# Decoder layer with a mixture of experts: GpSimd makes four of the eight W1 rests in place of VectorE

## Chip, core and metric

The kernel runs on one core of one Trainium2 chip. Times are device microseconds (us) of one execution. TensorE does the matrix products into PSUM; VectorE, ScalarE and GpSimd do the elementwise work in SBUF (GpSimd does not touch PSUM here); SyncE issues most DMAs and GpSimd issues the indirect ones. In the profile they are PE (PEld for its weight loads), DVE, ACT, POOL and SP.

## What is computed

A decoder layer over 8 sequences of 512 tokens with 256 features: linear attention, residual and layer norm; causal cross attention with 16 heads, residual and layer norm; then a mixture of experts, residual and layer norm. Only the last part is touched by the change:

```python
gout = xt @ Wg.T                        # xt: 4096 x 256, 8 experts
topv, topi = top_k(gout, 2)
w = softmax(topv); comb = scatter of w into 8 columns
g = einsum('th,efh->etf', xt, W1) + b1  # W1: 8 x 512 x 256
v = einsum('th,efh->etf', xt, W2) + b2
h = silu(g) * v
out = sum over the experts of (h @ W3.T + b3) * comb
```

## The kernel before

**Stages.** Eight rounds of attention (one per sequence) fill the first two thirds. An epilogue finishes the last sequence. The routing then sorts the 8192 pairs of token and expert into 71 tiles of 128 rows, each for one expert. The tile loop gathers a tile's rows, runs both up products, the gate and the down product, and adds the rows back by an indirect DMA. Last, the mix normalises all rows.

**Two parts of a weight.** TensorE multiplies the experts' up weights in a rounded form. To keep precision each weight is held as a rounded high part and a rest (weight minus high part), and each product is run three times: high by high, high by rest, rest by high (`up`, L773). `w1H` and `w1L` hold high part and rest of W1, `w2H` and `w2L` those of W2. An expert takes 1024 columns of each. ScalarE makes the high parts of W1 (`round_w1`, L929, event `r_w1h`). VectorE makes the rests of W1 (`w1_rest`, L1304 to L1308, event `r_w1l`): a subtraction with both inputs in SBUF. The rests of W2 come another way: TensorE subtracts by identity matrices into PSUM (`w2_rest`, L723, two halves per expert) and ScalarE copies them out (`rest_w2`, L937, event `r_w2l`).

**Order of the routing.** Each engine runs its own list in the order written. VectorE: the rests of W1 for experts 0 to 3, the last logits, the best two of the last sequence, a chain of small dependent steps with counts and prefix sums (L1342 to L1385; `done` makes each wait for the one before), then eight blocks of one-hot tables (L1401, L1402, L1404), each of which TensorE turns into part of the list (L756). When all eight are in, VectorE makes the gather list (L1408 to L1412, event `r_gat`), the expert table (L1414 to L1418, event `r_tab`) and then the rests for experts 4 to 7 (L1419, L1420). ScalarE rounds W1 for experts 4, 5, 6 and 7 while VectorE is in the small steps. TensorE does `w2_rest` for experts 6 and 7 after the eight list products. GpSimd waits in all this for `r_gat` (L1606) and then issues the first four gathers (L1589).

**The first tile.** TensorE waits at L803 to L806 for the expert table, the third weight, all eight rests of W1 and all sixteen halves of the rests of W2, and in `tokensT` (L767) for the gathered rows. It transposes them, ScalarE rounds them (L985), VectorE makes their rest (L1445), and the up products start (L777). The bias rows of a tile are loaded by SyncE after `r_tab` (L475, L476).

Of the kernel before, what the change touches and what calls it, by code (L numbers as in the profile page):

```python
# [19 lines left out]
F32 = mybir.dt.float32  # L20
# [5 lines left out]
ALU = mybir.AluOpType  # L26
# [7 lines left out]
DC = DIM // P  # L34
# [6 lines left out]
NE, FF, TOPK = 8, 512, 2  # L41
# [145 lines left out]
def decoder_kernel(nc, x, xT, cT, Wq, Wk, Wv, Wp, bq, bk, bv, bp, WQ, WK, WV, WO, bQ, bK, bV, bO,  # L187
# [4 lines left out]
    with ExitStack() as ctx:  # L192
        def sb(name, shape, dt=F32):
            return ctx.enter_context(nc.sbuf_tensor(name, shape, dt))

        def sem(name):
            return ctx.enter_context(nc.semaphore(name))
# [13 lines left out]
        w1H = sb("w1H", [P, NE * DC * FF], F32R)  # L211
# [12 lines left out]
        w1L, w2L = (sb(name, [P, NE * DC * FF], F32R) for name in ("w1L", "w2L"))  # L224
# [4 lines left out]
        def view(stage, *shape, dt=F32):  # L229
            n = int(np.prod(shape)) * (4 if dt in (F32, F32R, U32, I32) else 2 if dt == BF16 else 1) // 4  # L230
            a = used[stage]
            used[stage] += n
            assert used[stage] <= ARENA, used
            v = arena[:, a:a + n]
            if dt != F32:
                v = v.bitcast(dt)
            if len(shape) > 1:
                names = "abc"[:len(shape)]
                v = v.rearrange(f"p ({' '.join(names)}) -> p {' '.join(names)}",
                                **dict(zip(names[1:], shape[1:])))  # L240
            return v
# [39 lines left out]
        w1_raw, w2_raw = view(1, NE * DC * FF), view(1, NE * DC * FF)  # L281
# [51 lines left out]
        r_w1h, r_w1l, r_w2h, r_w2l = sem("w1_rounded"), sem("w1_rest"), sem("w2_rounded"), sem("w2_rest")  # L333
# [164 lines left out]
        def _(pe):  # L498
# [236 lines left out]
            for _, job, k in epilogue().table:  # L735
                if (job, k) == ("x2T", 0):
                    pe.wait_ge(s_negI, 1)
                    pe.wait_ge(d_z, at(NB, PAIRS, 0))
                    w2_rest(0)
                    w2_rest(1)  # L740
                product(epilogue(), job, k)
# [89 lines left out]
        def _(act):  # L831
# [118 lines left out]
            for _, job, k in epilogue().table:  # L950
                read(epilogue(), job, k)
# [63 lines left out]
        def _(ve):  # L1015
# [288 lines left out]
            def w1_rest(e):  # L1304

                part = slice(e * DC * FF, (e + 1) * DC * FF)
                ve.wait_ge(r_w1h, e + 1)
                V.tensor_tensor(w1L[:, part], w1_raw[:, part], w1H[:, part].bitcast(F32), ALU.subtract).then_inc(r_w1l, 1)  # L1308
# [3 lines left out]
            for _, job, k in r.table:  # L1312
                if job == "gate":
                    for e in range(NE // 2):
                        w1_rest(e)
                read(r, job, k)
                if job == "wo":
                    out_stats(r, k)
                    if k < TT - 1:
                        n = (ROWTILES - TT) // (TT - 1) + 1  # L1320
                        best_two(k * n, min((k + 1) * n, ROWTILES - TT))
                    if k == TT - 1:
                        out_mean_var(r)
                        V.tensor_copy(iota_m, cst[:, C_IOTA:C_IOTA + P].unsqueeze(2).to_broadcast([P, P, 2])).then_inc(r_iota, 1)
                        V.tensor_copy(rowtile_b, cst[:, C_CODE:C_CODE + ROWTILES]).then_inc(r_iota, 1)
                        x2_rows(r, 0)
                        x2_rows(r, 1)
# [88 lines left out]
            done(V.tensor_reduce(expert_f, past, AX_X, ALU.add))  # L1416
            done(V.tensor_scalar(expert_f, expert_f, float(NE - 1), None, ALU.min))
            V.tensor_copy(expert[:, :], expert_f).then_inc(r_tab, 1)  # L1418
            for e in range(NE // 2, NE):  # L1419
                w1_rest(e)  # L1420

            def gate_places():
                done(V.tensor_scalar(part_i, code_i, 1, None, ALU.bitwise_and))
# [83 lines left out]
        def _(po):  # L1507
            G = nc.gpsimd
# [94 lines left out]
                po.wait_ge(m_pick, s + 1)  # L1603


            po.wait_ge(r_gat, 1)  # L1606
            po.wait_ge(s_x2out, 32 * NB)
            po.wait_ge(s_sum, 16)
# [49 lines left out]
```

## Time and profile before

| | us |
|---|---|
| median of 3 runs | 1435.85 |
| their range | 1431.54 to 1437.91 |
| the profiled execution, whole | 1434.71 |
| its span, first to last instruction | 1432.9 |
| TensorE busy | 1284.4 (90%) |
| VectorE busy | 985.5 (69%) |
| ScalarE busy | 724.8 (51%) |
| GpSimd busy | 578.7 (40%) |

The share of busy time is a mean over stages with different limits. The view that follows the chain of work back from the last instruction tells which engine set the end at each moment; the timeline tells what each engine did beside it. Between 940 us and 1016 us of the span the chain runs through the epilogue and the routing, and from there through the tile loop.

### The profile page before, as it was taken

The numbers are of one execution on the slowest core, as the hardware profiler recorded it, in microseconds if no ns is written. First come the engines' busy times: TensorE is split into PE (matmuls) and PEld (weight loads), VectorE is DVE, ScalarE is ACT, GpSimd is POOL, SyncE is SP. The second block draws the span as 40 slices with busy tenths as digits, with TensorE's granted clock in tenths as the row PEclk, the third lists the DMA queues.
The fourth block names the chain that finished last, engine by engine and source line by source line (L and its number), as shares of the span: only waits on it lengthen the run. The fifth ranks groups of instructions, "written<-read, shape, count | busy, mean of one in ns | idle before, by whom it ended". The sixth has DMA issues, their size and how long they took to land.

```text
span 1432.9 us, 27224 instructions
## 1 busy us (share of the span) xinstructions
PE 1284.4 (90%) x8124; PEld 923.9 (64%) x8200; DVE 985.5 (69%) x3237; ACT 724.8 (51%) x1899; POOL 578.7 (40%) x838
## 2 busy tenths in 40 slices
PE   5798899899899899899989989987899999999990
PEld 4465676576576576576557646555688888888870
DVE  5788678767767767767866876758655555555554
ACT  2466656656746656656665664656322222222224
POOL 0235426425424523533542542420344454454434
PEclk9699999999999999999999999998899999999995
DMA  7000000000000001000000000056477776766757
GB/s 253 17 16 1 30 31 16 31 30 16 31 22 25 31 1 45 1 31 31 16 30 31 16 2 30 1 220 192 106 149 148 149 150 150 148 151 149 149 117 242
DMA packets 75755, 107.67 MB, mean 75 GB/s; under 512 B 12800, under 2 KB 40960, under 8 KB 75488
## 3 DMA queue, kind: packets, MB, share of 16 engines
q1 hardware_dynamic: 61984, 87.25, 21.7%
q0 software_dynamic: 13632, 18.69, 7.6%
q8 instruction: 72, 1.18, 0.3%
q14 instruction: 67, 0.55, 0.1%
HBM read 83.87 MB, written 22.05 MB: 74 GB/s over the span
## 4 chain that ended last, share of the span: by engine, by line
PE 67%; DVE 15%; ACT 9%; issue 6%; DMA 2%; POOL 0%; SPq 0%; DVEq 0%; ACTq 0%; POOLq 0%
PE PS L777 14%; PE PS L679 10%; PE PS L799 9%; PE PS L663 7%; PE PS L590 6%; ACT arena L871 5%; PE PS L653 4%; DVE arena L1124 4%; PE PS L516 4%; ACT w2H L847 2%; PE PS L579 2%; PE PS L791 2%; PE PS L542 2%; DVE w1H L1133 2%; PE PS L508 1%
## 5 line engine op out<-in xcount | busy, mean ns | idle before, releaser
L1564 POOL TENSOR_SCALAR arena<-arena 128x512 f32<-128x512 f32 (+3 forms) x512 | 276.7, 545 | 420.6 <-DVE arena L1129 417.5
L871 ACT ACTIVATE arena<-arena 128x512 f32<-128x512 f32 (+3 forms) x512 | 285.6, 559 | 173.0 <-DVE arena L1124 169.1
L1124 DVE CUSTOM_DVE_ANT_0 arena<-PS,cst 128x512 f32<-128x512 f32 (+3 forms) x512 | 243.2, 476 | 10.3 <-PE PS L653 9.9
L663 PE MATMUL PS<-cst,arena 128*128 128x128 f32 x1280 | 225.4, 288 | 20.3 <-ACT arena L895 9.0
L663 PEld LDWEIGHTS PS<-cst,arena 128*128 128x128 f32 x1280 | 141.9, 143 | 102.6 <-issue 47.6
L653 PE MATMUL PS<-w2H 64*128 64x512 f32 (+3 forms) x1536 | 191.2, 355 | 15.6 <-DVE arena L1124 13.5
L1598 POOL DMA_INDIRECT sum_rows<-arena,scatter_l x71 | 112.5, 1585 | 183.1 <-DVE arena L1465 115.5
L993 ACT ACTIVATE hT<-PS 128x512 f32<-128x512 f32 x71 | 42.4, 598 | 276.0 <-PE PS L791 276.0
L653 PEld LDWEIGHTS PS<-w2H 64*128 64x128 f32 x1536 | 116.7, 189 | 82.0 <-DVE arena L1124 52.3
L679 PE MATMUL PS<-arena 128*64 128x512 f32 (+3 forms) x1024 | 158.1, 450 | 10.1 <-DVE w2H L1035 7.6
L895 ACT ACTIVATE arena<-PS 128x512 f32<-128x512 f32 (+3 forms) x256 | 110.0, 430 | 109.5 <-PE PS L663 109.4
L799 PE MATMUL PS<-arena,hT 128*128 x568 | 141.1, 391 | 0.9 <-ACT hT L993 0.9
L1035 DVE SCALAR_TENSOR_TENSOR w2H<-PS,arena,w2H 128x512 fp32r<-128x512 f32 x128 | 95.7, 748 | 58.5 <-ACT w2H L847 56.6
L679 PEld LDWEIGHTS PS<-arena 128*64 128x64 f32 x1024 | 74.8, 139 | 91.1 <-issue 79.2
L1149 DVE COPY arena<-PS 128x512 f32<-128x512 f32 (+3 forms) x256 | 124.4, 486 | 11.4 <-PE PS L663 11.3
L799 PEld LDWEIGHTS PS<-arena,hT 128*128 128x128 f32 x568 | 102.1, 189 | 34.8 <-issue 23.7
L590 PE MATMUL PS<-w2H,w1H 128*128 128x256 f32 x768 | 100.6, 288 | 1.5 <-issue 1.5
L590 PEld LDWEIGHTS PS<-w2H,w1H 128*128 128x128 f32 x768 | 94.9, 191 | 3.7 <-issue 1.7
L871 ACT ACTIVATION_READ_ACCUMULATOR arena<-arena 128x1 f32 x512 | 96.7, 189 | 0.0
L1589 POOL DMA_INDIRECT arena<-x_rows,gather_l x71 | 72.3, 1019 | 58.7 <-DVE gather_l L1412 33.6
L1047 DVE TENSOR_TENSOR arena<-PS,arena 128x512 f32<-128x512 f32 x64 | 44.1, 691 | 70.1 <-PE PS L579 69.5
L1450 DVE TENSOR_TENSOR arena<-PS,arena 128x512 f32<-128x512 f32 x71 | 49.1, 692 | 60.2 <-PE PS L777 60.1
(175 smaller groups left out, 2207.4 us busy)
## 6 DMA issues: line engine op xcount, KB each, us to landing
arena<-in_b SPq DMA_DIRECT2D x142, 256.0 KB, 4.6
arena<-in_xT SPq DMA_DIRECT2D x8, 512.0 KB, 3.6
arena<-in_cT SPq DMA_DIRECT2D x8, 512.0 KB, 5.2
arena<-in_x SPq DMA_DIRECT2D x8, 512.0 KB, 3.9
x_rows<-arena SPq DMA_DIRECT2D x8, 512.0 KB, 3.5
sum_rows<-arena SPq DMA_DIRECT2D x8, 512.0 KB, 4.7
arena<-in_W1T SPq DMA_DIRECT2D x1, 4096.0 KB, 24.1
arena<-in_W3T SPq DMA_DIRECT2D x1, 4096.0 KB, 16.4
```

Of the source, the lines that this page charges most:

```text
L590: last = mm(B7[:, 0:DIM], z_part[:, p, t * P:(t + 1) * P], w_part[:, p, :], start=p == 0 and n == 0, stop=p == PAIRS - 1 and n == 2)
L653: last = mm(banks[e][:, 0:n], q_part[half, p % 2, t * P:(t + 1) * P], k_part[half, p % 2, 0:n], start=n_part == 0, stop=n_part == 2)
L663: last = nc.tensor.transpose(PS[:, 4 + e, j * P:(j + 1) * P], prob[:, u % BUFS, j * P:(j + 1) * P], ident)
L679: last = mm(PS[e * HD:(e + 1) * HD, 6, j * P:SEQ], V_s[:, p % 2, j, e * HD:(e + 1) * HD], PT[2 * (p % 2) + e][:, j, j * P:SEQ], start=j == ...
L777: last = mm(PS[:, bank + h, :], x_part[:, h, k * P:(k + 1) * P], w_part[:, k * FF:(k + 1) * FF], start=k == 0 and n == 0, stop=k == DC - 1 ...
L799: last = mm(PS[:, 6, 0:DIM], hT[:, f * P:(f + 1) * P], w_e[:, f * DIM:(f + 1) * DIM], start=f == 0, stop=f == FC - 1)
L871: A(prob[:, b, 0:n], prob[:, b, 0:n], ACT.Exp, bias=smin[:, b:b + 1], scale=-1.0, accum_out=ssum[:, b:b + 1]).then_inc(a_e, 1)
L895: A(PT[2 * (p % 2)][:, 0:t + 1, t * P:(t + 1) * P], PS[:, 4, 0:(t + 1) * P].rearrange("p (a b) -> p a b", b=P), ACT.Copy).then_inc(a_t, 1)
L1124: V.tensor_tensor_reduce(prob[:, b, 0:n], PS[:, score_bank(r, u), 0:n], cst[:, C_MASK + SEQ - n:C_MASK + SEQ], 1.0, 3.0 * FAR, ALU.add, AL ...
L1149: V.tensor_copy(PT[2 * (p % 2) + 1][:, 0:t + 1, t * P:(t + 1) * P], PS[:, 5, 0:(t + 1) * P].rearrange("p (a b) -> p a b", b=P)).then_inc(d ...
L1564: G.tensor_scalar(prob[:, b, 0:n], prob[:, b, 0:n], sinv[:, b:b + 1], 1.0, ALU.mult, ALU.mult).then_inc(g_n, 1)
L1598: G.indirect_dma_start(out=sum_d, out_offset=bass.IndirectOffsetOnAxis(ap=scatter_l[:, s:s + 1], axis=0), in_=yo[:, h, :], in_offset=None, ...
```

## The change

The four subtractions for experts 4 to 7 are taken from VectorE's list, where they stood behind the expert table, and put into GpSimd's list ahead of its wait for the gather list. Each of them now waits for ScalarE's rounding of its expert. They count on the same event, and TensorE's wait for eight of them is unchanged.

```diff
@@ -1416,8 +1416,6 @@
             done(V.tensor_reduce(expert_f, past, AX_X, ALU.add))
             done(V.tensor_scalar(expert_f, expert_f, float(NE - 1), None, ALU.min))
             V.tensor_copy(expert[:, :], expert_f).then_inc(r_tab, 1)
-            for e in range(NE // 2, NE):
-                w1_rest(e)
 
             def gate_places():
                 done(V.tensor_scalar(part_i, code_i, 1, None, ALU.bitwise_and))
@@ -1603,6 +1601,11 @@
                 po.wait_ge(m_pick, s + 1)
 
 
+            for e in range(NE // 2, NE):
+                part = slice(e * DC * FF, (e + 1) * DC * FF)
+                po.wait_ge(r_w1h, e + 1)
+                G.tensor_tensor(w1L[:, part], w1_raw[:, part], w1H[:, part].bitcast(F32), ALU.subtract).then_inc(r_w1l, 1)
+
             po.wait_ge(r_gat, 1)
             po.wait_ge(s_x2out, 32 * NB)
             po.wait_ge(s_sum, 16)
```

## Rows read from the trace of the kernel before

**Rows 1.** Chain of work that ended last: start us, length us, work; around the first tile.
```profile
1010.99 4.55 DVE w1L L1308 x4
...
1015.74 0.42 PE PS L770 x2
...
1017.23 2.92 PE PS L777 x6
...
1024.77 0.66 PE PS L791 x4
```

**Rows 2.** Timeline: start, length us, engine, line, operation, [idle before]; three engines near 1010 us.
```profile
1012.20 0.60 ACT L940 ACTIVATE w2L<-PS 128x512 fp32r<-128x512 f32 x1 [0.50 <-PE PS L732]
...
1009.29 1.46 POOL L1589 DMA_INDIRECT arena<-x_rows,gather_l  x1 [33.62 <-DVE gather_l L1412]
1011.06 1.91 POOL L1589 DMA_INDIRECT arena<-x_rows,gather_l  x1 [0.30 <-issue]
...
1012.42 0.38 SPq L476 DMA_DIRECT2D arena<-in_b  x1
```

**Rows 3.** DMA issues at 1009.0 to 1010.9 and 1010.9 to 1013: last number, us to landing.
```profile
arena<-x_rows,gather_l POOLq DMA_INDIRECT x1, 3.2
...
arena<-in_b SPq DMA_DIRECT2D x2, 256.0 KB, 4.4
```

**Rows 4.** Timeline of ScalarE: the high parts of W1, experts 4 and 5, then 7.
```profile
990.27 1.99 ACT L931 ACTIVATE w1H<-arena 128x1024 fp32r<-128x1024 f32 x2
...
995.01 1.08 ACT L931 ACTIVATE w1H<-arena 128x1024 fp32r<-128x1024 f32 x1
```

**Rows 5.** Groups by line and shape on GpSimd: busy us, mean ns | idle before.
```profile
L1564 POOL TENSOR_SCALAR arena<-arena 128x256 f32<-128x256 f32 x128 | 60.9, 480 | 111.6 <-DVE arena L1129 110.2
L1564 POOL TENSOR_SCALAR arena<-arena 128x128 f32<-128x128 f32 x128 | 47.6, 372 | 79.8 <-DVE arena L1129 79.2
L1549 POOL TENSOR_TENSOR arena<-arena 128x256 f32<-128x256 f32 x32 | 23.4, 731 | 37.3 <-DVE arena L1129 37.3
```

**Rows 6.** One line, all its instructions: min/median/max ns, first and last start.
```profile
L1066 DVE SCALAR_TENSOR_TENSOR arena<-arena x16: 680/688/1150, 20.3 to 802.2; 128x512 f32<-128x512 f32 x16
```

**Rows 7.** Timelines of VectorE and GpSimd, 100 to 103 us, in a round.
```profile
100.21 1.15 DVE L1066 SCALAR_TENSOR_TENSOR arena<-arena 128x512 f32<-128x512 f32 x1
...
101.36 0.67 DVE L1047 TENSOR_TENSOR arena<-PS,arena 128x512 f32<-128x512 f32 x1
...
100.09 0.73 POOL L1549 TENSOR_TENSOR arena<-arena 128x256 f32<-128x256 f32 x1
100.79 1.02 POOL L1564 TENSOR_SCALAR arena<-arena 128x384 f32<-128x384 f32 x1
101.79 0.73 POOL L1549 TENSOR_TENSOR arena<-arena 128x256 f32<-128x256 f32 x1
102.50 0.58 POOL L1564 TENSOR_SCALAR arena<-arena 128x384 f32<-128x384 f32 x1
```

**Rows 8.** Timeline of VectorE in the small steps of the routing, 991 to 996 us.
```profile
991.57 0.42 DVE L1374 TENSOR_TENSOR arena<-arena,PS 128x256 f32<-128x256 f32 x1
...
992.47 0.42 DVE L1376 TENSOR_TENSOR arena<-arena 128x256 f32<-128x256 f32 x1
992.93 0.43 DVE L1378 TENSOR_TENSOR arena<-arena 128x256 f32<-128x256 f32 x1
993.39 0.42 DVE L1379 TENSOR_REDUCE arena<-arena 128x32 f32<-128x256 f32 x1
...
994.76 0.20 DVE L1381 CAST arena<-arena 128x64 int32<-128x64 f32 x1
```

**Rows 9.** Timeline of TensorE: a pair of W2 rest products near 986 and 1008 us.
```profile
985.52 1.91 PE L731 MATMUL PS<-arena,cst 128*128 128x512 f32 x2
...
1007.59 1.06 PE L731 MATMUL PS<-arena,cst 128*128 128x512 f32 x2
```

**Rows 10.** A stretch: busy us and count of each engine, PEclk (granted), DMA share, GB/s.
```profile
1016.20:1023.00 6.80, 5.77 (x15) 4.51 (x16) 3.27 (x15) 2.66 (x4) 2.15 (x3) 0.53 0.62 156
```

## Prediction

> **What bounds the kernel now.** I read the chain of waits first, around the place of the edit. VectorE's four rests of W1 stand on it with 4.55 us, from 1010.99 to 1015.53; TensorE's first transposes follow at 1015.74 and the up products at 1017.23 [rows 1]. So the four subtractions do set the start of the tile loop. Ahead of them the chain is VectorE's small steps and one-hot tables, each waiting for the one before; a microsecond added there is a microsecond on the end. Behind them the chain is TensorE, tile after tile. The second view is the timeline of the other engines at that moment, for what would be late next. The third is GpSimd's timeline: it waits 33.62 us for the gather list [rows 2], so it has the time for the moved work. The fourth is the question on which the sum turns: what GpSimd and VectorE do to each other when both read SBUF. The routing has no such pair, so I looked for it in the attention rounds.
>
> **Removed from VectorE: 4.55 us on the chain.** What is late next decides how much of it comes back. Of TensorE's waits ahead of the first tile, the last copy of the W2 rests ends at 1012.20 + 0.60 = 1012.80 [rows 2]. The first gather is issued at 1009.29 [rows 2] and lands after 3.2 us, at 1012.5 [rows 3]. The loads of the third weight are long in. So the first transposes can start at about 1013.0 in place of 1015.74: 2.7 us are won, not 4.55, as long as the list is ready when it is now.
>
> **Added to GpSimd: four subtractions of 1024 columns.** The trace has none of this size there. The nearest row is the two-input operation of 256 columns, 731 ns [rows 5]. Its price without any fixed share gives the upper bound, 4 x 0.731 = 2.92 us each. The fixed share can be read from the one-input operation: 372 ns at 128 columns and 480 at 256, so 108 ns per 128 columns and 0.26 us at none [rows 5]. With that, 0.26 + 4 x (0.731 - 0.26) = 2.13 us each. I take 2.13, since two shapes of the same engine show that fixed share, and keep 2.92 as the other end. Together 8.5 us (bound 11.7).
>
> The Trainium skill, GPSIMD Engine Reference, section Performance versus the Vector engine, gives 4497 ns for a two-input add of 2048 columns; halved, an estimate of 2.25 us. By it the sum below would be some 0.5 us higher. No run here shows it yet.
>
> **When they run.** ScalarE rounds experts 4 and 5 in two operations that take 1.99 us from 990.27, so the first is done at about 991.3; the last is done at 995.01 + 1.08 = 996.1 [rows 4]. Each of GpSimd's waits for `r_w1h` therefore ends before or as the operation before it ends, and by 2.13 us each they would be done by about 1000 without any disturbance, 1002.9 at 2.92 us. Both are ahead of the first gather (1009.29) [rows 2], so behind these waits nothing is delayed: the gathers, which are next in GpSimd's list, find an idle engine. No DMA moves. TensorE's wait for eight rests ends early.
>
> **What they do to VectorE.** Here the change costs. In a round VectorE started a two-input operation with both inputs in SBUF at 100.21, while GpSimd was in one of its own from 100.09 to 100.82. VectorE's took 1.15 us [rows 7], against a median of 0.688 [rows 6]: 0.46 longer, most of what was left of GpSimd's. GpSimd's next, from 100.79, took 1.02 us where the same shape took 0.58 at 102.50 [rows 7]: it waited until VectorE's was over. Yet at 101.36 VectorE ran an operation with one input in PSUM for 0.67 us, and GpSimd's 0.73 beside it is its usual length [rows 5, 7]. So an operation of GpSimd and one of VectorE that reads two SBUF tensors exclude each other whole, and one that reads PSUM passes.
>
> Replayed in the small steps: GpSimd starts at about 991.4 and holds until 993.5. VectorE's two steps with an input in PSUM (from 991.57 on) pass. L1376, due at 992.47 [rows 8], waits until 993.5: 1.1 us. GpSimd's second goes in behind it, from 993.9 to 996.1, and L1378 waits for it: 2.1 us. The third goes in behind that. The reduction L1379 (0.42 us, one input) [rows 8] I let pass, so the second L1378 waits 1.7 us. The fourth goes in behind it, the second L1379 passes, and L1381 or what follows it waits 1.7 us. That is 1.1 + 2.1 + 1.7 + 1.7 = 6.6 us; from the other side 8.5 less what passes beside it (1.1 at the start, twice 0.43), so 6.5. I take 6.5. At 2.92 us an operation it is 11.7 - 2.0 = 9.7. If the five small casts and shifts L1381 to L1385 pass as well, it is 1.1 less, 5.4. If nothing excludes anything, it is nil; a gain is excluded, since VectorE's steps lose no wait. After some 1001 us GpSimd is done and the tables run as now.
>
> The Trainium skill, SBUF — State Buffer, section Who interferes with whom, states this as a rule: the second read port of VectorE is GpSimd's own, taken as an exclusive lock, by a VectorE operation with two SBUF inputs against a GpSimd one that reads. The pair at 100 us agrees (0.46 us). The page goes further than the rows: it lets reductions pass, and makes the bf16 two-input tables contend too; no row here shows that.
>
> **Sum.** The list, the table, the W2 rests of experts 6 and 7 (queued on TensorE behind the list products) and the gathers all come 6.5 us later. The first tile starts 2.7 us sooner after them. Net +3.8 us, on the profiled execution 1434.71 + 3.8 = 1438.5. Its median is 1.1 above that execution, so the median to expect is 1435.85 + 3.8 = 1439.65, say 1439.6.
>
> **Two terms of the clock, kept for the range.** From 1016.20 to 1023.00 the granted clock is 0.53 on average, the lower of its two levels (1.2 GHz) in most of it [rows 10], after TensorE had stood idle for 3.6 us; the first tile has its six up products in 2.92 us. In the changed kernel that idle time is 0.9 us. If the clock stays up, TensorE is sooner through, but the tile's bias rows, issued at 1012.42 [rows 2] and landed 4.4 us later at 1016.8 [rows 3], then hold VectorE: bias 0.7, gate table and silu 1.9, gate product 0.75, so the next transposes at 1020.2 in place of 1024.77 [rows 1]. That is 4.55 us in all, 1.8 beyond the 2.7. Against it, TensorE waits longer for the list, and its four pairs of W2 rest products behind the list may meet the lower level: the two products of L731 take 1.91 us there and 1.06 at the upper one [rows 9], and a whole pair some 2.1 against 1.1. Four pairs would cost 4.2 us. I give neither the upper hand.
>
> **Rivals.**
> *Nothing contends here (gain).* The rounds show the exclusion for 256 to 512 columns; GpSimd might hold the port only piece by piece in a long operation, or VectorE slip between. Then the gain stands alone: -2.7 us (1433.2), with the clock -4.5 (1431.3). For it speaks only that the pair is not in the routing's trace. Chance 0.2.
> *The W2 rests run at the lower clock (slower).* Place: TensorE's four pairs after the list; price 4.2 us on top of 3.8, so +8.0 (1443.9). It decides once TensorE's products after the list take 1.9 us instead of 1.06. For it: it stands idle for some 7 us more before the list products. Against: the pairs at 1007.59 ran at the upper level right after the list products [rows 9]. Chance 0.12.
> *The long operation has no fixed share (slower).* 2.92 us each, delay 9.7, net +7.0 (1442.9). Chance 0.1.
> *GpSimd gets no turn.* If VectorE's back-to-back operations keep it out until the tables are over, just ahead of TensorE's products at 1007.59 [rows 9], its 8.5 us end at 1016.1, the gathers start there and the first lands 3.2 us later: first tile at 1019.5, +3.8, the forecast's time by another way (1439.6). Against it: GpSimd's wait at 100.79 ended after one operation of VectorE [rows 7]. Chance 0.03.
> *Forecast:* whole exclusion at about 2.1 us each, +1.5 to +5. Chance 0.55.
>
> **Range and chances.** 0.5% is 7.2 us, about what a measurement of this kernel can tell from no change. The likeliest case gives 1437 to 1441. Down to 1432 most of the gain rival is in; up to 1444 both slower ones. The gain can't reach 7.2 us by any sum here, so faster is 0.03, for scatter. Slower is 0.13: the clock rival is 0.8 beyond the bound, the price rival just short of it. The same: 0.84.
>
> **What would show it.** Right: in the changed kernel four GpSimd operations of about 2.1 us from 991.4 on; L1376, L1378 and L1381 of VectorE with 1 to 2.5 us in place of 0.2 to 0.4, L1374 and L1379 unchanged; the gather list at about 1015.5; the first transposes at about 1019.5, right behind the last W2 rest. Wrong: VectorE's steps at their old lengths and a first tile at 1013; or the tables L1401 to L1404 stretched instead, which would mean that GpSimd came later or took longer. The forecast is wrong in sign if the list isn't delayed by more than 2.7 us.

## The result

| | before | changed |
|---|---|---|
| median of 14 runs, us | 1432.03 | 1437.81 |
| range, us | 1429.43 to 1437.91 | 1434.53 to 1442.98 |
| ratio, 95% interval | | 1.0038 (1.0026 to 1.0050) |
| span of the profiled execution, us | 1432.9 | 1432.7 |
| GpSimd busy, us | 578.7 | 586.9 |

The change costs 5.4 us (0.38%, by the interval 3.7 to 7.2). That lies under the 0.5% (7.2 us) that the prediction took for "the same", with a chance of 0.84, and the interval ends at that bound. The two profiled spans are equal all the same. The changed kernel's profiled execution came to the routing 5.4 us earlier: its first L1366 started at 984.96 against 990.36 before. That this is as much as the change costs is chance. Nothing of the change runs until then. The lead grew round by round. One and the same operation of ScalarE (L884) started at 836.92 before and at 832.80 in the changed kernel, and had waited 2.57 us for TensorE's L679 in the one and 1.03 in the other. At the next such place, between 955 and 960 us, TensorE had the upper clock in the changed kernel's execution. The stretch view of the changed kernel (length, busy us and count of PE, PEld, DVE, ACT, POOL, granted clock, DMA share, GB/s):

```profile
955.00:960.00 5.00, 4.91 (x41) 4.94 (x42) 1.62 (x14) 3.05 (x4) 0.00 (x0) 1.00 1.04 386
```

and of before, where the granted clock is 0.66 on average (each execution is at another point of its work there, since the one is ahead):

```profile
955.00:960.00 5.00, 4.01 (x16) 1.69 (x16) 0.22 (x2) 0.70 (x2) 0.00 (x0) 0.66 1.04 387
```

So two profiles can't be compared by their spans here, only from a common point on. I take VectorE's first copy of L1366 (the start of the prefix sums in the small steps) as that point, and the first tile's hidden transposes (L791) as the end; behind them both kernels take 5.3 us per tile. The stage between the two, in one profile of each kernel, cut at what each piece waits for:

| us | small steps, to first L1401 | tables and list, to L1408 | to end of last W2 rest | to first transposes | to hidden transposes | sum |
|---|---|---|---|---|---|---|
| before | 5.55 | 11.88 | 5.01 | 2.94 | 9.03 | 34.41 |
| changed | 13.09 | 12.25 | 6.68 | 0.25 | 6.57 | 38.84 |
| difference | +7.54 | +0.37 | +1.67 | -2.69 | -2.46 | +4.43 |

Five numbers tell the change: a large cost in the small steps, two small costs that come with the lower clock, and two gains.

**The cost.** GpSimd's four in the changed kernel (min/median/max ns, first and last start), then VectorE's timeline beside them:

```profile
L1607 POOL TENSOR_TENSOR w1L<-arena,w1H x4: 2343/2358/2399, 985.4 to 992.4; 128x1024 fp32r<-128x1024 f32 x4
```

```profile
985.49 2.35 DVE L1366 COPY arena<-arena 128x4 f32<-128x4 f32 x1
987.76 0.15 DVE L1367 TENSOR_TENSOR arena<-arena 128x4 f32<-128x4 f32 x1
987.94 2.24 DVE L1371 TENSOR_TENSOR arena<-arena 128x8 f32<-128x8 f32 x1
990.21 2.27 DVE L1372 TENSOR_SCALAR arena<-arena 128x8 f32<-128x8 f32 x1
992.52 0.42 DVE L1374 TENSOR_TENSOR arena<-arena,PS 128x256 f32<-128x256 f32 x1
992.98 0.42 DVE L1375 TENSOR_TENSOR arena<-arena,PS 128x256 f32<-128x256 f32 x1
993.43 1.61 DVE L1376 TENSOR_TENSOR arena<-arena 128x256 f32<-128x256 f32 x1
```

Four VectorE steps, of which three work on 4 or 8 columns, take 1.6 to 2.35 us in place of 0.17 to 0.42. Each sat out one GpSimd operation. Their excess is 2.18 + 2.07 + 2.10 + 1.19 = 7.54 us, the whole difference of the first column. The two steps that read PSUM kept their 0.42, with the fourth GpSimd operation (992.4 to 994.8) beside them.

**The gains and the clock.** The chain of waits of the changed kernel (start, length us, work), against [rows 1, 9]:

```profile
1009.13 1.13 PE PS L756 x8
1010.26 1.80 PE PS L731 x2
...
1014.16 0.86 PE PS L731 x2
...
1016.38 0.61 ACT w2L L940
1016.99 0.24 issue
1017.23 0.42 PE PS L770 x2
...
1018.73 1.65 PE PS L777 x6
...
1021.03 1.28 ACT L989
1022.33 0.64 ACT arena L989
...
1022.99 0.76 DVE arena L1456
...
1023.80 0.66 PE PS L791 x4
```

VectorE's rests are off the chain. The first transposes follow the last W2 rest by 0.25 us. The first two products of L731 run at the lower clock (1.80 against 0.86 further down), the next two in part (1.44), and the first tile at the upper one (1.65 for six up products against 2.92). The stretch view of the changed kernel has both levels in the column after POOL:

```profile
1008.00:1013.50 5.50, 5.28 (x22) 3.34 (x20) 3.94 (x12) 1.38 (x2) 1.46 (x1) 0.50 0.00 0
1016.20:1023.00 6.80, 4.83 (x22) 3.62 (x22) 3.91 (x17) 3.28 (x5) 2.71 (x3) 1.00 0.83 198
```

### The profile page after: what moved, and what is told of

Read it like the earlier page. It is cut to its first block, busy times and chain, and to the rows that moved or that the text cites. A ratio compares the mean times of both kernels' runs of the same rounds, so it can differ in the third digit from the quotient of the medians.

```text
span 1432.7 us, 27224 instructions
## 1 busy us (share of the span) xinstructions
PE 1278.1 (89%) x8124; PEld 920.5 (64%) x8200; DVE 988.2 (69%) x3233; ACT 724.9 (51%) x1899; POOL 586.9 (41%) x842
## 4 chain that ended last, share of the span: by engine, by line
PE 65%; DVE 16%; ACT 10%; issue 7%; DMA 2%; POOL 0%; SPq 0%; DVEq 0%; ACTq 0%; POOLq 0%
PE PS L777 14%; PE PS L679 10%; PE PS L799 9%; PE PS L663 6%; PE PS L590 6%; ACT arena L871 5%; PE PS L653 4%; DVE arena L1124 4%; ACT w2H L847 2%; PE PS L579 2%; PE PS L516 2%; PE PS L791 2%; PE PS L542 2%; PE PS L508 1%; DVE w1H L1133 1%
## 5 line engine op out<-in xcount | busy, mean ns | idle before, releaser
L679 PE MATMUL PS<-arena 128*64 128x512 f32 (+3 forms) x1024 | 154.3, 442 | 8.9 <-DVE w2H L1035 7.6
L679 PEld LDWEIGHTS PS<-arena 128*64 128x64 f32 x1024 | 73.6, 137 | 87.2 <-issue 75.6
L847 ACT ACTIVATE w2H<-PS,arena 128x512 fp32r<-128x512 f32 x128 | 85.7, 670 | 5.7 <-PE PS L559 4.2
```

Source lines behind the costliest of these rows:

```text
L679: last = mm(PS[e * HD:(e + 1) * HD, 6, j * P:SEQ], V_s[:, p % 2, j, e * HD:(e + 1) * HD], PT[2 * (p % 2) + e][:, j, j * P:SEQ], start=j == ...
L847: A(high[:, k % 2, :], B6, ACT.Identity, bias=bias[:, k:k + 1]).then_inc(a_h, 1)
```

## Experiments

Ratios are against runs of the kernel before on the same chip; us are worked out from the ratio and before's median there. All stages by the cuts of the table above:

| kernel | steps | tables | W2 rests | to transposes | first tile | stage | to before | whole, us (95%) |
|---|---|---|---|---|---|---|---|---|
| before | 5.55 | 11.88 | 5.01 | 2.94 | 9.03 | 34.41 | | |
| changed | 13.09 | 12.25 | 6.68 | 0.25 | 6.57 | 38.84 | +4.4 | +5.4 (3.7 to 7.2) |
| cost_alone | 12.68 | 12.31 | 5.68 | 2.21 | 8.96 | 41.84 | +7.4 | +6.5 (4.2 to 8.7) |
| gain_alone | 5.56 | 11.88 | 5.01 | 0.25 | 7.97 | 30.67 | -3.7 | -2.6 (-4.9 to -0.4) |
| write_only | 7.10 | 12.36 | 6.12 | 0.24 | 7.96 | 33.78 | -0.6 | -1.1 (-3.7 to 1.4) |
| in_tables | 5.55 | 20.90 | 5.01 | 0.25 | 8.05 | 39.76 | +5.4 | +6.0 (4.0 to 8.0) |
| two_on_gpsimd | 8.75 | 11.94 | 5.01 | 0.67 | 8.21 | 34.58 | +0.2 | +1.4 (-1.6 to 4.3) |
| clock_up | 11.89 | 11.77 | 5.01 | 0.25 | 7.47 | 36.39 | +2.0 | +1.9 (-0.4 to 4.2) |
| vector_only | 5.55 | 12.03 | 4.87 | 0.25 | 7.59 | 30.29 | -4.1 | -2.3 (-4.6 to 0.0) |
| vector_only_again | 5.55 | 12.04 | 4.84 | 0.25 | 7.99 | 30.67 | -3.7 | -2.1 (-4.3 to -0.1) |
| rest_first | 5.55 | 12.06 | 4.86 | 0.24 | 8.02 | 30.73 | -3.7 | -2.6 (-4.3 to -0.9) |
| vector_only_clock_up | 5.55 | 17.10 | 4.86 | 0.26 | 7.89 | 35.66 | +1.3 | +2.7 (0.4 to 4.9) |

The stage is that of one profile per kernel; its difference to before lies inside the interval of the runs in every line. The theory: a GpSimd operation that reads SBUF and a VectorE one with two SBUF inputs, or a small copy or scale, exclude each other whole, so the change puts GpSimd's time on VectorE's chain and takes off only what the W2 rests leave. The main rival: the loss comes by TensorE's clock or GpSimd's presence, not by exclusion.

**cost_alone.** GpSimd's work added, into an unused bf16 area, nothing removed. VectorE's own rests wait for it, which costs nothing, since GpSimd is done long before.

```diff
             for e in range(NE // 2, NE):
+                ve.wait_ge(r_scr, e - NE // 2 + 1)
                 w1_rest(e)
...
+            for e in range(NE // 2, NE):
+                part = slice(e * DC * FF, (e + 1) * DC * FF)
+                po.wait_ge(r_w1h, e + 1)
+                G.tensor_tensor(scratch, w1_raw[:, part], w1H[:, part].bitcast(F32), ALU.subtract).then_inc(r_scr, 1)
+                po.wait_ge(r_scr, e - NE // 2 + 1)
```

> The kernel before with VectorE's four rests left where they are, and GpSimd making the same four subtractions once more, at the changed kernel's place, into an unused area (their results go nowhere). Only the cost of GpSimd's work is added, nothing is taken away. Theory (a GpSimd operation and a VectorE operation with two SBUF inputs, or a small copy or scale, exclude each other whole): from the first step L1366 to the first table L1401 VectorE takes some 13 us in place of 5.6, four or so of its steps have 1.6 to 2.4 us, and the whole kernel is 6 to 9 us slower than before. Rival (nothing is excluded, the slowing of the changed kernel came from TensorE's clock or from the moved wait): the steps keep their lengths and the time is within 2 us of before.

Measured: steps 12.68 us, whole +6.5. VectorE's timeline (its lines stand one higher in this kernel, L1373 is L1372):

```profile
989.58 2.37 DVE L1373 TENSOR_SCALAR arena<-arena 128x8 f32<-128x8 f32 x1
991.98 0.42 DVE L1375 TENSOR_TENSOR arena<-arena,PS 128x256 f32<-128x256 f32 x1
992.44 0.42 DVE L1376 TENSOR_TENSOR arena<-arena,PS 128x256 f32<-128x256 f32 x1
992.89 1.75 DVE L1377 TENSOR_TENSOR arena<-arena 128x256 f32<-128x256 f32 x1
994.68 2.45 DVE L1379 TENSOR_TENSOR arena<-arena 128x256 f32<-128x256 f32 x1
997.16 0.42 DVE L1380 TENSOR_REDUCE arena<-arena 128x32 f32<-128x256 f32 x1
997.62 2.00 DVE L1379 TENSOR_TENSOR arena<-arena 128x256 f32<-128x256 f32 x1
999.65 0.42 DVE L1380 TENSOR_REDUCE arena<-arena 128x32 f32<-128x256 f32 x1
```

Here GpSimd started 1 us after the first L1366, not 0.5, and other steps were caught. The reductions keep 0.42 with GpSimd busy beside them. The exclusion costs 7.1 us in the steps with nothing taken away, and no VectorE step there waits for TensorE; the rival falls as the cause of the step cost. What is left to it is the 0.4 and 0.7 us more in the tables and the W2 rests.

**gain_alone.** No rests for experts 4 to 7 on any engine; `w1_rest` behind the table is left out, TensorE waits for four, and the third product reads the high part again.

```diff
-                up(e, h, 1, w1H, w1L, m_g)
+                up(e, h, 1, w1H, w1H, m_g)
-            pe.wait_ge(r_w1l, NE)
+            pe.wait_ge(r_w1l, NE // 2)
-            for e in range(NE // 2, NE):
-                w1_rest(e)
```

> The kernel before without the rests of experts 4 to 7 at all, on neither engine; the tile loop's third product takes the high part twice in place of the rest, so it has as many instructions as ever (what it computes lacks the rests of W1). Theory: what the removal alone is worth is bounded by the W2 rests and the first gather: first transposes at about 2.7 us sooner after the list, and the first tile at the upper clock, together 3 to 5 us faster than before. Rival (the four rests were worth their whole 4.55 us, and the clock adds to it): 6 to 7 us faster.

Measured: the transposes 0.25 us behind the last W2 rest, 2.69 sooner, and 1.06 more in the first tile, in part of which the clock was still low. Whole -2.6, just under the 3 to 5 that I expected, into which the interval (-4.9 to -0.4) reaches; 6 to 7 us are excluded. So 4.55 us on the chain of waits were worth 2.7, and the shorter first tile 1.1 more.

**write_only.** GpSimd's four subtractions become memsets of the same areas: SBUF is written and not read.

```diff
-                G.tensor_tensor(w1L[:, part], w1_raw[:, part], w1H[:, part].bitcast(F32), ALU.subtract).then_inc(r_w1l, 1)
+                G.memset(w1L[:, part].bitcast(F32), 0.0).then_inc(r_w1l, 1)
```

> The changed kernel with GpSimd's four subtractions replaced by four memsets of the same areas: they write SBUF and read nothing (the rests of experts 4 to 7 are zero). Theory (a read port is shared): VectorE's L1376 and L1378, two inputs in SBUF, keep 0.42 us even where a memset runs beside them; a small copy or scale that uses both ports may wait. Time 3 to 5 us faster than before if few steps wait. Rival (GpSimd's whole instruction shuts VectorE out whatever it does, or the delay has to do with GpSimd being busy): steps of VectorE with two SBUF inputs wait for the rest of the memset, as in the changed kernel.

The memset's timeline row, and VectorE's rows in the same stretch:

```profile
989.71 0.95 POOL L1607 MEMSET w1L<- 128x1024 f32 x1 [0.97 <-ACT w1H L931]
```

```profile
988.07 0.69 DVE L1372 TENSOR_SCALAR arena<-arena 128x8 f32<-128x8 f32 x1
...
989.71 0.42 DVE L1376 TENSOR_TENSOR arena<-arena 128x256 f32<-128x256 f32 x1
990.17 0.43 DVE L1378 TENSOR_TENSOR arena<-arena 128x256 f32<-128x256 f32 x1
...
992.00 0.62 DVE L1381 CAST arena<-arena 128x64 int32<-128x64 f32 x1
```

Beside this memset two-input steps run at their old 0.42 and 0.43. The one-input steps L1366 (4 columns), L1372 and L1381 still wait for the memsets beside them, 0.6, 0.5 and 0.4 us (the first two end at 987.8 and 988.7, the last starts at 991.6). The two-input L1367 behind that L1366 shows 0.74; it started 0.08 us after the copy and ends with it, so whether it waited by itself can't be told. So there are two exclusions: a step with two SBUF inputs waits for a GpSimd operation that reads, and a small copy, cast or scale also for one that only writes. The Trainium skill, SBUF — State Buffer, section Who interferes with whom, says both (the second for what runs in a two-port mode), and the trace agrees, 0.42 against 1.61 us for L1376. The three waits (1.6 us in the steps) and the lower clock (W2 rests 6.12, tables 12.36) took up what was won, so the whole is -1.1 (-3.7 to 1.4) where I had expected 3 to 5 us faster if few steps waited.

**in_tables.** The same four subtractions, held back until the first list product.

```diff
+            po.wait_ge(r_list, 1)
             for e in range(NE // 2, NE):
```

> The changed kernel with one more wait on GpSimd ahead of its four subtractions, for the first of the eight list products, so that they run beside VectorE's tables (L1401, L1402, L1404: bf16, two inputs in SBUF). Theory (those contend as well): the small steps have their old lengths, the tables wait four times some 2 us, the list comes 7.5 to 9 us late, and the time is like the changed kernel's or 1 to 3 us worse, 5 to 8 us slower than before. Rival (bf16 two-input operations at their faster rate pass): the tables keep 0.45 and 0.68 us and the time is 3 to 5 us under before, as in the run with the removal alone.

```profile
1000.34 2.84 DVE L1402 TENSOR_TENSOR arena<-arena 128x1024 bf16<-128x1024 bf16 x1
1003.10 2.60 DVE L1404 TENSOR_TENSOR arena<-arena 128x584 bf16<-128x584 bf16 x1
1005.62 2.60 DVE L1401 TENSOR_TENSOR arena<-arena 128x584 bf16<-128x584 bf16 x1
1008.15 2.83 DVE L1402 TENSOR_TENSOR arena<-arena 128x1024 bf16<-128x1024 bf16 x1
```

Four tables in a row wait 2.15 us each over their usual 0.68 and 0.45, then the rest is as ever: +9.0 us in the tables, nothing in the steps, whole +6.0, as expected. The bf16 form waits as well. VectorE and GpSimd take turns, one operation each, so GpSimd isn't kept out; its long operation sets the price of each turn.

**two_on_gpsimd.** Experts 4 and 5 on GpSimd, 6 and 7 on VectorE.

```diff
-            for e in range(NE // 2, NE):
+            for e in range(NE - 2, NE):
                 w1_rest(e)
...
+            for e in range(NE // 2, NE - 2):
+                part = slice(e * DC * FF, (e + 1) * DC * FF)
+                po.wait_ge(r_w1h, e + 1)
+                G.tensor_tensor(w1L[:, part], w1_raw[:, part], w1H[:, part].bitcast(F32), ALU.subtract).then_inc(r_w1l, 1)
```

> The changed kernel with only the first two of the four rests on GpSimd (experts 4 and 5); VectorE makes those of experts 6 and 7 at their old place. Theory: from the first step L1366 to the first table VectorE takes 5.6 + some 3.7 us (two operations of 2.2 us, less what passes beside the steps that read PSUM), and of the 2.7 us that can be won 2.3 come back, so 1 to 3 us slower than before, about half of the changed kernel's loss. Rival (the loss doesn't come from GpSimd's operations one by one, but from GpSimd being in the routing at all, or from TensorE's idle time): the loss is that of the changed kernel, 4 to 6 us.

Steps +3.2, first transposes -2.3, first tile -0.8: +0.2 in the stage, +1.4 (-1.6 to 4.3) in the whole. The cost goes with the number of operations (3.2 for two; 6.3 to 7.5 for four, by where they start), and taking two rests off already gives nearly the whole gain. The rival's 4 to 6 us is not met in the stage.

**clock_up.** The changed kernel with idle products on TensorE.

```diff
+            for k in range(8):
+                mm(PS[:, 7, :], ident, cst[:, 0:FF], start=True, stop=True)
             for c in range(ROWTILES * TOPK // HOT):
+                if c >= 1:
+                    mm(PS[:, 7, 0:256], ident, cst[:, 0:256], start=True, stop=True)
```

> The changed kernel with idle products on TensorE (identity by constants, into an unused bank): eight of 512 columns ahead of the eight list products and one of 256 columns between each two. Nothing else is changed. Theory: in the changed kernel the first two pairs of W2 rest products behind the list, and the last list product, ran at the lower clock and cost 2.1 us; here the clock stays at the upper level, from the first list step to the end of the W2 rests takes 5.0 us in place of 6.7, and the time is 1.5 to 2.5 us below the changed kernel's, so 2 to 4 us slower than before. Rival (the clock has no share in the changed kernel's loss, or the idle products hold up the list): as slow as the changed kernel or slower, 5 to 8 us over before.

From L1408 to the last W2 rest 5.01 us in place of 6.68, the tables 11.77 in place of 12.25, whole +1.9 (-0.4 to 4.2) against before, at the edge of the 2 to 4 that I expected. So the 2.0 us in these two pieces are the clock's. They are not 2.0 us of the end, though. The first tile is 0.9 longer here, with the clock at its upper level in it too: the transposes came sooner after the list, and VectorE waited for the bias rows, which it did not in the changed kernel (both rows are VectorE's bias step):

```profile
1020.54 0.69 DVE L1448 TENSOR_TENSOR arena<-PS,arena 128x512 f32<-128x512 f32 x1
```

```profile
1025.94 0.69 DVE L1452 TENSOR_TENSOR arena<-PS,arena 128x512 f32<-128x512 f32 x1 [1.39 <-DMA arena<-in_b]
```

The clock's net cost in the changed kernel is therefore about 2.15 - 0.9 = 1.25 us. The steps were 1.2 us shorter (6.3 over before in place of 7.5), because GpSimd started 1.0 us after the first L1366 and not 0.5. Its timeline rows (L1380 is L1376, L1382 is L1378, L1385 is L1381):

```profile
994.40 1.57 DVE L1380 TENSOR_TENSOR arena<-arena 128x256 f32<-128x256 f32 x1
996.01 2.48 DVE L1382 TENSOR_TENSOR arena<-arena 128x256 f32<-128x256 f32 x1
...
998.98 2.00 DVE L1382 TENSOR_TENSOR arena<-arena 128x256 f32<-128x256 f32 x1
...
1001.46 1.77 DVE L1385 CAST arena<-arena 128x64 int32<-128x64 f32 x1
```

**vector_only** and **vector_only_again.** A version to beat both: no rest on GpSimd, VectorE's in its own gaps, and TensorE waits for them only where it reads them.

VectorE, ahead of the wait for the last list product, and behind the expert table:

```diff
+            w1_rest(4)
             ve.wait_ge(r_list, ROWTILES * TOPK // HOT)
...
-            for e in range(NE // 2, NE):
-                w1_rest(e)
...
             ve.wait_ge(r_tab, 1)
+            w1_rest(5)
+            w1_rest(6)
             tokens_rest(*tile(0, 0))
+            w1_rest(7)
```

TensorE, in place of `up_g` of the first tile:

```diff
-            pe.wait_ge(r_w1l, NE)
             pe.wait_ge(r_w2l, 2 * NE)
             tokensT(*tile(0, 0))
             e = expert_of(0)
-            up_g(e, *tile(0, 0))
+            pe.wait_ge(m_xs, 1)
+            wH, wL = (w[:, ds(e * (DC * FF), DC * FF)] for w in (w1H, w1L))
+            for k in range(DC):
+                for x_part in (xgTH, xgTL):
+                    mm(PS[:, 1, :], x_part[:, 0, k * P:(k + 1) * P], wH[:, k * FF:(k + 1) * FF], start=k == 0 and x_part is xgTH, stop=False)
+            pe.wait_ge(r_w1l, NE)
+            for k in range(DC):
+                last = mm(PS[:, 1, :], xgTH[:, 0, k * P:(k + 1) * P], wL[:, k * FF:(k + 1) * FF], start=False, stop=k == DC - 1)
+            last.then_inc(m_g, 1)
```

> From the kernel before, with all rests on VectorE and none on GpSimd: expert 4's in the 0.9 us in which VectorE waits for the last list product, 5 and 6 behind the expert table, then the first tile's token rest, then expert 7's; TensorE starts the first tile without waiting for W1's rests, runs its four products with the high part first, and waits for the rests only ahead of the two that read them. Theory: the first transposes come right behind the last W2 rest, so this gives what the run with the removal alone gave, a stage 3 to 4 us shorter, and 1.5 to 4 us faster than before. Rival (the rests beside the first gathers delay their landing, and the first tile waits for rows or bias): within 1 us of before.

> The kernel with all rests on VectorE once more, on another chip session, since its interval reached to no change. Theory: 1 to 4 us faster than before, stage from L1366 to the hidden transposes 30 to 31 us. Rival (the first interval's lower half was chance): within 1 us of before.

Stages 30.29 and 30.67, against 30.67 in gain_alone: all that the removal gave, with the whole work done. Ratios 0.9984 (0.9968 to 1.0000) and 0.9985 (0.9970 to 0.9999). That is 2 us, at the edge of what these runs tell from none. Against the changed kernel's 1.0038, which was taken beside other runs of before, it is 0.54%.

**rest_first.** The same with the second tile's token rest ahead of the first tile's bias sum.

```diff
+            tokens_rest(*tile(0, 1))
             gate_bias(*tile(0, 0))
             pick_gate(*tile(0, 1))
-            tokens_rest(*tile(0, 1))
```

> The kernel with all rests on VectorE and one more exchange: VectorE makes the token rest of the second tile ahead of the first tile's bias sum, which waited 0.5 us for the bias rows' DMA with the token rest behind it. Theory: TensorE's idle 1.25 us ahead of the second tile's up product goes, but the first tile's gate chain (bias rows, silu, gate product) then sets the hidden transposes, so the stage is at most 0.3 us shorter and the time the same. Rival (TensorE's product sets it): 1.2 us shorter.

Stage 30.73, first tile 8.02 against 7.99: no difference, as expected. Ratio 0.9982 (0.9970 to 0.9994).

**vector_only_clock_up.** The idle products on top of it.

> The kernel of the run with all rests on VectorE in VectorE's and TensorE's gaps, with the idle products on TensorE of the other run. Theory: the clock stays up into the first tile, from its transposes to the hidden transposes takes some 6.6 us in place of 8 to 9, so another 0 to 1.5 us below the run without them. Rival (the idle products only delay the list, since VectorE and not TensorE sets its pace): no gain or up to 1 us worse than without them.

The rival held, and by more than it said (some 5 us worse than without the idle products, against up to 1): tables 17.10 us, whole +2.7. VectorE waited for TensorE:

```profile
999.73 4.45 PE L752 MATMUL PS<-cst 128*128 128x512 f32 x10
...
1004.76 0.47 DVE L1412 TENSOR_TENSOR arena<-arena 128x584 bf16<-128x584 bf16 x1 [5.09 <-PE PS L760]
```

Eight products of 0.86 us are 6.9 us. They fit in the changed kernel, where TensorE waited 9.24 us for the tables, and not here, where the steps are short and it waits 1.5 (before's value). I had sized them for the one and used them in the other.

## Why the prediction was right, point by point

**The sign and size.** Forecast +3.8 us, with +1.5 to +5 for the likeliest case; measured +5.4 (3.7 to 7.2) in the runs and +4.43 in the stage. The median 1437.81 lies in the range and 1.8 below the forecast; before's own median was 3.8 us lower in these 14 runs than in the three shown, so the difference is the thing to compare.

**What comes back: 2.7 of 4.55.** 2.69 in the changed kernel and in gain_alone. The last W2 rest was the next wait, as read from its end at 1012.80.

**GpSimd's price: 2.13 us, right.** The records say 2.34 to 2.40, but they hold GpSimd's own wait for the VectorE step between two of them. What a turn costs VectorE is shown by the tables of in_tables, which wait 2.15 us each, and by L1366, L1371 and L1372 of the changed kernel, 2.07 to 2.18. The fixed share read from the one-input operation carried over, and the bound of 2.92 wasn't needed. The estimate of 2.25 us from the Trainium skill, GPSIMD Engine Reference, section Performance versus the Vector engine, lies between the turn and the records.

**The step cost: 7.5 us in place of 6.5.** The term that was off is what passes beside GpSimd. I had 2.0 us of it: two steps with an input in PSUM at the start, and two reductions. In the changed kernel it was 4 x 2.15 - 7.54 = 1.1 us, mostly the two PSUM steps, which take 0.9.

**Which steps wait.** The rule of the pair at 100 us held: two SBUF inputs wait, an input from PSUM passes. The reductions passed as I had assumed. The place was half wrong: I named L1376, L1378 and L1381, and the changed kernel's profile has L1366, L1371, L1372 and L1376. GpSimd started there 0.5 us after the first L1366, against the 1.0 that before's profile gave, as ScalarE's first rounding ended sooner relative to VectorE's steps. In cost_alone it started 1.0 us after and caught L1372, L1376 and both L1378, three of them those of the replay. In clock_up it started 1.0 us after as well, a moment behind L1372, and caught exactly the four that I named, with waits of 1.15, 2.05, 1.58 and 1.57 us against my 1.1, 2.1, 1.7 and 1.7. So the replay was right for the start that it assumed, and the start wasn't. The sum depends on it by 1.2 us (7.5, 7.1 and 6.3): the next VectorE step of a kind that waits pays for the rest of GpSimd's operation, a 4-column copy like a 256-column one.

**The clock.** I gave neither of two terms the upper hand; both came: +2.0 for the W2 rests and the list, half of what four slow pairs would cost, and -2.5 in the first tile, more than the 1.8 I allowed, since the bias rows didn't hold VectorE there. The two belong together: the slow W2 rests put the transposes off but not the bias rows, and where they were fast (clock_up) the bias rows held VectorE and the tile took 7.47 us, near the 7.2 of my sum (1013.0 to 1020.2). Their sum is -0.4. The slower rival by the clock therefore decided nothing, though its mechanism was real. That the forecast came within 0.6 us of the stage is luck in this part: it left out 2.0 and -2.5 us, and they cancelled; with the step cost 1.0 too low that makes the difference of 3.8 and 4.43.

**Rivals.** No contention is refuted by cost_alone. GpSimd without a turn is refuted by in_tables. The long operation at 2.92 us wasn't seen: 2.79 at most (in_tables), with its waits.

## To carry to other kernels

Moving two-input work from VectorE to an idle GpSimd takes it off VectorE's list but not off its time: while GpSimd runs an operation that reads SBUF, the next VectorE operation with two SBUF inputs, and the next small copy, cast or scale, waits for the end of it, down to the 4 columns seen here. Idle time of GpSimd is free only where VectorE waits, reads PSUM or reduces; look for that stretch before moving anything. And ask of a piece on the chain what is late next: here 4.55 us stood on it and 2.7 were to be had. They were had in the stage by moving the rests into VectorE's gaps and the wait to the product that needs the data; of the whole time that was some 2 us, hardly more than these runs can tell from none.

## What the runs showed of the hardware that I had not expected

One-input copies, casts and scales of 4 to 64 columns wait for a GpSimd memset (0.62 to 0.81 us in place of 0.17 to 0.20), while two-input operations pass it at 0.42 (256 columns) and 0.17 (L1371, 8 columns).

VectorE's rests had also slowed GpSimd's gathers. Before, the second and third gather issue took 1.91 and 1.93 us beside them (the first of them is in [rows 2]), and in the changed kernel 0.98 and 0.95. It isn't a plain rule: in vector_only one issue beside a rest kept 0.98 us, and why is open.

And the point at which an execution reaches the routing moves by 8 us between profiles of kernels that are the same until there (the first L1366 starts between 984.93 and 992.96 in the twelve profiles of this study), more than any change of the whole time measured here.
